# A four-layer block on one core: the feed-forward input split into f16 halves before a DMA transpose, the mean of x subtracted on DVE, and new order tables

## The chip, the cores and the metric

The kernel runs on one core of a Trainium2 chip. The core has TensorE (PE, with its weight loads shown apart as PEld), VectorE (DVE), ScalarE (ACT), GpSimd (POOL) and SyncE (SP), which here only issues DMA transfers. The metric is the device time of one execution in microseconds, lower is better. Before the change the median of three runs is 583.98 us (583.19 to 584.12).

## The reference, cut to what matters

The input x is [4, 1024, 256] in f32. Four sublayers follow one another, each as `x = x + layernorm(f(layernorm(x)))`:

```python
x = x + _layernorm(_L0_attn_ref(_layernorm(x, axis=-1), ...), axis=-1)   # a scan over the sequence (state space)
x = x + _layernorm(_L0_ffn_ref(_layernorm(x, axis=-1), ...), axis=-1)    # one linear layer 256 -> 256
x = x + _layernorm(_L1_attn_ref(_layernorm(x, axis=-1), ...), axis=-1)   # attention over 1024 positions
x = x + _layernorm(_L1_ffn_ref(_layernorm(x, axis=-1), ...), axis=-1)    # the feed-forward layer of this change
```

The last of them computes `h = x @ W_fc.T + gate * (x @ v.T @ fast_b.T @ u.T)`, `relu(h)` squared, and a second product back to 256, with ternary weights and 1024 hidden units.

## The kernel before, in words

A batch is 1024 rows, kept as eight tiles of 128 rows by 256 columns, and nearly every step works on a pair of tiles (j = 0 to 3). The sublayers have short names: l0 (scan), f0 (linear), a (attention), f1 (feed-forward). Products run in f16: an f32 operand is split into a high part (HI, the value rounded to f16) and a low part (LO, what is left), and three products of parts, or two where the other operand is exact in f16, are added up in PSUM.

The work of one batch has a front half (l0, f0, and the input of the attention with its products G and V) and a back half (scores, softmax, pv, wo, then f1). The program has three pieces. The `..._FIRST` tables run the preparation of the weights and the front of batch 0. The `..._STEPS` tables are the body of a loop that runs three times and holds the back of batch b together with the front of batch b+1. The `..._LAST` tables run the back of the last batch. Each engine has its own table, a list of steps "name.j" that it carries out strictly in that order; semaphores make a step wait for what it reads and for the buffers that it writes. So a step that waits holds up everything behind it in its engine's table. The SP queue has no table before: in each batch it issues the 16 DMA transposes of the softmax parts (for each j the HI part, then the LO part), then the load of a later batch, then the stores.

The input of the feed-forward layer is brought into columns in these steps, four times a batch: `a_res` (DVE) adds the attention's output to the residual, `f1_stat` (DVE, then POOL) gives the reciprocal deviation, `f1_norm` (DVE, L1289) writes the scaled tile in f32 to `xn_b`, `f1_xT` on PE transposes it with four f32 transposes of 128x128 (L671) into a PSUM bank of the ring `ps_T`, `f1_xT` on ACT copies the bank as HI part to `xT_b` (L953), and `f1_xT` on DVE subtracts to get the LO part (L1375). Then `low.0` (after pairs 0 and 1) and `low.1` (after 2 and 3) multiply `xT_b` with the small matrix vT, ACT and DVE split the result into three bf16 parts `tT`, and `fc.0` to `fc.3` and `fc.4` to `fc.7` need that `tT`. The steps pv, wo, f1_xT, low and proj use the two banks of `ps_T` in turn.

`l0_center` (ACT, L946) subtracts the mean of x in place, eight tiles a batch, before the residual of l0 is added.

Of the kernel before, what the change touches and what calls it, by code (L numbers as in the profile page):

```python
# [41 lines left out]
PE_STEPS = steps("""
    scores.0 scores.1 scores.2 l0_xT.0 l0_xT.1 scores.3 pv.0 l0_xT.2 l0_proj.0 l0_xT.3 scores.4 l0_proj.1 pv.1
    scores.5 wo.0 scores.6 pv.2 scores.7 pv.3 pv.4 wo.1 pv.5 l0_out.0 l0_out.1 wo.2 pv.6 l0_out.2 f1_xT.0 pv.7
    f1_xT.1 wo.3 low.0 f1_xT.2 l0_out.3 f0_xT.0 fc.0 fc.1 fc.2 f1_xT.3 f0_xT.1 fc.3 low.1 f0_out.0 f0_out.1 fc.4
    fc.5 f0_xT.2 fc.6 fc.7 f0_xT.3 proj.0 f0_out.2 proj.1 f0_out.3 proj.2 a_xT.0 a_xT.1 proj.3 a_xT.2 a_xT.3 G.0
    G.1 V.0 V.1
""")
PE_LAST = steps("""
    scores.0 scores.1 scores.2 scores.3 pv.0 pv.1 scores.4 scores.5 wo.0 scores.6 pv.2 pv.3 scores.7 pv.4 wo.1  # L50
    pv.5 wo.2 pv.6 f1_xT.0 pv.7 f1_xT.1 wo.3 low.0 fc.0 f1_xT.2 fc.1 f1_xT.3 fc.2 low.1 fc.3 fc.4 fc.5 fc.6 fc.7
    proj.0 proj.1 proj.2 proj.3
""")
ACT_FIRST = steps("""
    softplus_A.0 l0_xT.0 ssm_T.0 l0_center.0 w_hi.0 l0_xT.1 wo_T.0 rank_T.0 fc_sums.0 l0_xT.2 lin.0 qk_v.0 o_T.0
    u_T.0 l0_xT.3 pr_sums.0 l0_proj.0 l0_proj.1 abs.0 v_T.0 u_fast.0 exp.0 ln.0 dA.0 fc_T.0 ct.0 w_hi.1 fc_T.1
    l0_center.1 pr_T.0 pr_T.1 l0_center.2 pr_scales.0 u_sum.0 w_hi.2 l0_out.0 w_hi.3 l0_out.1 l0_out.2 l0_out.3
    l0_center.3 f0_xT.0 f0_xT.1 f0_out.0 f0_out.1 f0_xT.2 f0_xT.3 f0_out.2 w_hi.4 f0_out.3 a_xT.0 a_xT.1 a_xT.2
    a_xT.3 G.0 G.1 V.0 V.1
""")  # L60
ACT_STEPS = steps("""
    scores.0 p_hi.0 scores.1 l0_center.0 l0_xT.0 p_hi.1 l0_xT.1 l0_center.1 l0_center.2 scores.2 l0_xT.2 p_hi.2
    l0_proj.0 l0_xT.3 pv.0 scores.3 p_hi.3 l0_proj.1 scores.4 pv.1 abs.0 exp.0 p_hi.4 ln.0 wo.0 dA.0 scores.5
    ct.0 p_hi.5 pv.2 scores.6 p_hi.6 pv.3 pv.4 wo.1 scores.7 pv.5 p_hi.7 l0_out.0 wo.2 pv.6 l0_out.1 f1_xT.0
    pv.7 f1_xT.1 l0_out.2 wo.3 low.0 l0_center.3 l0_out.3 fc.0 f1_xT.2 f0_xT.0 fc.1 sq.0 fc.2 f1_xT.3 sq_hi.0
    f0_xT.1 sq_hi.1 low.1 sq.2 f0_out.0 fc.3 f0_out.1 sq_hi.2 fc.4 fc.5 sq_hi.3 sq.4 sq_hi.4 f0_xT.2 fc.6
    f0_xT.3 fc.7 sq.6 sq_hi.5 sq_hi.6 sq_hi.7 f0_out.2 f0_out.3 a_xT.0 a_xT.1 f1_norm_y.0 f1_norm_y.1 a_xT.2
    a_xT.3 G.0 G.1 V.0 V.1 f1_norm_y.2 f1_norm_y.3
""")
ACT_LAST = steps("""  # L70
    scores.0 p_hi.0 scores.1 p_hi.1 scores.2 p_hi.2 scores.3 p_hi.3 pv.0 pv.1 scores.4 wo.0 p_hi.4 pv.2 scores.5
    p_hi.5 pv.3 scores.6 pv.4 p_hi.6 wo.1 scores.7 pv.5 p_hi.7 wo.2 pv.6 f1_xT.0 pv.7 f1_xT.1 wo.3 low.0 fc.0
    f1_xT.2 sq.0 f1_xT.3 sq_hi.0 fc.1 fc.2 low.1 sq.2 sq_hi.1 sq_hi.2 fc.3 fc.4 sq.4 fc.5 sq_hi.3 sq_hi.4
    sq_hi.5 fc.6 fc.7 sq.6 sq_hi.6 sq_hi.7 f1_norm_y.0 f1_norm_y.1 f1_norm_y.2 f1_norm_y.3
""")
DVE_FIRST = steps("""
    l0_stat.0 ssm_norm.0 l0_norm.0 l0_stat.1 take.0 l0_norm.1 A_coef.0 l0_stat.2 l0_xT.0 l0_stat.3 l0_norm.2
    l0_xT.1 wo_center.0 l0_norm.3 w_lo.0 o_perm.0 v_norm.0 b_center.0 fc_scale.0 l0_xT.2 u_gate.0 lin_center.0
    o_center.0 l0_xT.3 biggest.0 fc_sign.0 pr_scale.0 big_diag.0 scales.0 delta.0 cum.0 pr_sign.0 num.0
    u_parts.0 rden.0 z.0 h_bound.0 s.0 w.0 v_parts.0 w_lo.1 xs.0 l0_res.0 f0_stat.0 h_one.0 l0_res.1 f0_stat.1  # L80
    h_scale.0 f0_norm.0 l0_res.2 f0_norm.1 l0_res.3 f0_xT.0 f0_stat.2 f0_xT.1 f0_stat.3 f0_norm.2 f0_norm.3
    f0_res.0 a_stat.0 f0_res.1 f0_xT.2 w_lo.2 f0_xT.3 a_stat.1 w_lo.3 a_norm.0 f0_res.2 w_lo.4 a_norm.1 a_stat.2
    f0_res.3 a_xT.0 a_stat.3 a_norm.2 a_xT.1 a_norm.3 a_xT.2 a_xT.3 G.0 G.1 V.0 V.1
# [12 lines left out]
""")
DVE_LAST = steps("""
    scores.0 scores.1 rinv.0 p_lo.0 p_lo.1 rinv.1 scores.2 scores.3 rinv.2 p_lo.2 rinv.3 pv.0 scores.4 pv.1
    rinv.4 p_lo.3 a_res.0 scores.5 p_lo.4 pv.2 scores.6 rinv.5 rinv.6 f1_stat.0 p_lo.5 pv.3 scores.7 pv.4 p_lo.6
    a_res.1 pv.5 f1_stat.1 f1_norm.0 p_lo.7 f1_norm.1 rinv.7 a_res.2 pv.6 f1_xT.0 pv.7 f1_xT.1 f1_stat.2  # L100
    f1_norm.2 low.0 a_res.3 f1_stat.3 f1_norm.3 f1_xT.2 f1_xT.3 sq_lo.0 low.1 sq_lo.1 sq_lo.2 sq_lo.3 sq_lo.4
    sq_lo.5 proj.0 sq_lo.6 sq_lo.7 f1_ystat.0 proj.1 f1_ystat.1 proj.2 f1_ystat.2 proj.3 f1_ystat.3
# [1454 lines left out]
```

## Time and profile before

| | us |
|---|---|
| median of three runs | 583.98 |
| the profiled execution, its own time | 585.86 |
| its span in the trace | 584.0 |
| prologue up to the first product of the attention | 100.67 |
| each of the three rounds of the loop | 123.13, 124.98, 121.06 |
| last piece | 101.66 |
| PE busy / DVE busy / ACT busy over the span | 501.3 / 437.5 / 355.1 |

The rounds are cut where the first `scores` product of a batch starts. A busy PE here counts matmuls that overlap in the pipeline: the duration of one is longer than the distance between the starts of two.

### The profile page before, as it was taken

How to read it: one execution, taken by the hardware profiler on the slowest of the kernel's cores; microseconds unless marked ns; L12 is line 12 of the kernel's file. 1: busy time of each engine (PE TensorE's matmuls, PEld its weight loads, DVE VectorE, ACT ScalarE, POOL GpSimd, SP SyncE). 2: the span in 40 equal slices, each digit the busy share in tenths (PEclk: the TensorE clock that was granted, in tenths of full speed). 3: DMA queues.
4: the chain of work that ended last, by engine and by line, in shares of the span. 5: the costliest groups of instructions: out<-in, count | busy, mean ns of one | idle time of the engine just before them, and what ended most of it. 6: DMA issues, size and time to landing. Idle time of an engine off the chain costs nothing.

```text
span 584.0 us, 9697 instructions
## 1 busy us (share of the span) xinstructions
PE 501.3 (86%) x3222; PEld 342.3 (59%) x3222; DVE 437.5 (75%) x1047; ACT 355.1 (61%) x691; POOL 225.0 (39%) x380
## 2 busy tenths in 40 slices
...
DMA packets 76303, 29.54 MB, mean 51 GB/s; under 512 B 70482, under 2 KB 72932, under 8 KB 76260
## 3 DMA queue, kind: packets, MB, share of 16 engines
...
q14 instruction: 12, 0.10, 0.1%
...
## 4 chain that ended last, share of the span: by engine, by line
PE 56%; DVE 20%; ACT 10%; issue 8%; DMA 2%; POOL 2%; SPq 1%; POOLq 0%; DVEq 0%; ACTq 0%
PE ps_S L663 24%; PE ps_T L663 12%; PE ps_F L663 6%; DVE nmax L1405 3%; PE ps_T L769 3%; PE ps_F L671 3%; DVE pre L1335 2%; PE ps_F L716 2%; PE ps_T L773 2%; DVE p_part L1390 2%; DMA pT<-p_part 2%; ACT pr L971 1%; DVE st_l L1273 1%; DVE on L1416 1%; PE ps_T L671 1%
## 5 line engine op out<-in xcount | busy, mean ns | idle before, releaser
L663 PE MATMUL ps_S<-xT_a,gT 128*128 128x512 f16 x384 | 87.5, 379 | 6.7 <-issue 5.0
L663 PE MATMUL ps_S<-xT_b,t_fc 128*128 128x512 f16 x256 | 68.7, 392 | 3.7 <-DVE tT L1401 3.7
L663 PEld LDWEIGHTS ps_S<-xT_a,gT 128*128 128x128 f16 x384 | 36.8, 98 | 49.4 <-issue 6.5
L769 PE MATMUL ps_T<-vv,pT 128*128 128x256 f16 x512 | 61.2, 273 | 2.9 <-DVE on L1416 2.9
L663 PE MATMUL ps_T<-t_pr,r 128*128 128x256 f16 x512 | 58.0, 273 | 0.2 <-DVE r L1432 0.2
L769 PEld LDWEIGHTS ps_T<-vv,pT 128*128 128x128 f16 x512 | 49.7, 98 | 12.9 <-DVE on L1416 3.9
L663 PEld LDWEIGHTS ps_T<-t_pr,r 128*128 128x128 f16 x512 | 50.0, 98 | 6.5 <-issue 0.7
L971 ACT ACTIVATE pr<-ps_S,nmax,c_qk 128x1024 f32<-128x1024 f32 x32 | 38.4, 1200 | 25.2 <-DVE nmax L1408 25.1
L671 PE MATMUL ps_F<-ident,xn_f 128*128 128x128 f32 x192 | 32.8, 305 | 17.8 <-DVE xn_f L1286 8.3
L1405 DVE TENSOR_REDUCE nmax<-ps_S 128x1 f32<-128x1024 f32 x32 | 38.8, 1213 | 9.3 <-PE ps_S L663 9.3
L898 ACT ACTIVATE xn_f<-ps_F 128x256 f32<-128x256 f32 x64 | 24.1, 386 | 35.6 <-PE ps_F L716 19.3
L663 PEld LDWEIGHTS ps_S<-xT_b,t_fc 128*128 128x128 f16 x256 | 25.4, 100 | 33.3 <-issue 7.6
L1489 POOL TENSOR_TENSOR ve_ay<-power_ay,eps_ay 128x2 f32<-128x2 f32 x16 | 7.0, 439 | 97.7 <-ACT xn_b L898 97.7
L1390 DVE TENSOR_TENSOR p_part<-pr,p_part 128x1024 f16<-128x1024 f32 x32 | 38.9, 1216 | 2.6 <-ACT p_part L978 2.6
L671 PEld LDWEIGHTS ps_F<-ident,xn_f 128*128 128x128 f32 x192 | 24.5, 156 | 25.4 <-issue 13.4
L1011 ACT ACTIVATE pr<-ps_S,sc_rl 128x512 f32<-128x512 f32 x48 | 30.3, 690 | 13.9 <-PE ps_S L663 13.7
L985 ACT ACTIVATE on<-ps_T,rinv 128x256 f16<-128x256 f32 x32 | 14.9, 470 | 36.4 <-PE ps_T L773 30.4
L773 PE MATMUL ps_T<-vv,pT 128*128 128x256 f16 x256 | 33.2, 273 | 3.2 <-DMA pT<-p_part 3.2
L1432 DVE TENSOR_TENSOR r<-pr,r 128x1024 f16<-128x1024 f32 x24 | 29.7, 1256 | 6.2 <-ACT r L1021 5.7
L978 ACT ACTIVATE p_part<-pr 128x1024 f16<-128x1024 f32 x32 | 33.6, 1050 | 0.9
L1524 POOL TENSOR_TENSOR pr<-pr 128x1024 f32<-128x1024 f32 x12 | 22.8, 1902 | 21.8 <-ACT pr L1011 21.8
L663 PE MATMUL ps_F<-w_lin,xT_f 128*128 128x256 f16 x192 | 29.7, 302 | 0.0
...
## 6 DMA issues: line engine op xcount, KB each, us to landing
...
pT<-p_part SPq DMA_TRANSPOSE x64, 3.2
...
```

The costliest lines, as they stand in the source:

```text
L663: last = pe.matmul(dst, lhsT, rhs, start=(n == 0), stop=(n == len(terms) - 1))
L671: last = pe.transpose(bank[:, k * D + t * P:k * D + (t + 1) * P], xn[:, tile, k * P:(k + 1) * P], ident[:, :])
L769: pe.matmul(out, pT[:, j % 2, HI, q, :], vv[:, r, q, :], start=(q == 0 and r == HI), stop=False)
L773: last = pe.matmul(out, pT[:, j % 2, LO, q, :], vv[:, HI, q, :], start=False, stop=(q == 7))
L898: last = act.activation(junk[:, t, :], bank[:, h * D:(h + 1) * D], ACT.Square, scale=1.0 / 16, accum_out=power[kind][:, t:t + 1])
L971: act.activation(pr[:, j % 2, :], S_bank(s).rearrange("p a n -> p (a n)"), ACT.Exp, bias=nmax[:, j:j + 1], scale=c_qk[:, 0:1], accum_out=r ...
L978: act.activation(p_part[:, j % 2, HI, :], pr[:, j % 2, :], ACT.Copy).then_inc(p_hi, 1)
L1011: last = act.activation(rl(j)[:, i * 512:(i + 1) * 512], S_bank(s)[:, i, :], ACT.Relu, scale=sc_rl[:, f:f + 1])
L1390: dve.tensor_tensor(p_part[:, j % 2, LO, :], pr[:, j % 2, :], p_part[:, j % 2, HI, :], ALU.subtract).then_inc(p_lo, 1)
L1405: dve.tensor_reduce(nmax[:, j:j + 1], S_bank(s).rearrange("p a n -> p (a n)"), AX_X, ALU.max, negate=True).then_inc(max_ready, 1)
L1432: dve.tensor_tensor(hidden(LO, j), squares(j), hidden(HI, j), ALU.subtract).then_inc(r2_ready, 1)
L1524: pool.tensor_tensor(rl(j), rl(j), rl(j), ALU.mult) \
```

## The change

The feed-forward input is no longer transposed on PE. ACT writes the HI part in f16 straight from the residual with the scale (`f1_hi`), DVE the LO part (`f1_lo`), both in natural layout and side by side in the room of `xn_b`, and one DMA transpose on SP (`f1_tr`) brings both parts of a pair, 128x1024 f16, into `xT_b`. For that the three column buffers `xT_f`, `xT_a` and `xT_b` get a new layout, `[P, 4, 2, KD, 256]`: pair first, then part. A product that reads 512 columns of them now reads two pieces of 256. `l0_center` moves from ACT to DVE. SP gets tables of its own. All tables are written anew; `f1_norm` and `f1_xT` are no longer in them (the f1_xT code remains but is not called).

```diff
+SP_STEPS = steps("""
+    p_hi.0 p_lo.0 p_hi.1 p_hi.2 p_lo.1 p_lo.2 p_hi.3 p_lo.3 p_hi.4 p_lo.4 p_hi.5 p_lo.5 p_hi.6 p_lo.6 p_hi.7
+    p_lo.7 f1_tr.0 f1_tr.1 f1_tr.2 f1_tr.3 load.0 store.0 store.1
+""")
...
+BY_DMA = ("f1",)
...
-        xT_b = sb("xT_b", [P, 2, KD, S], F16)
+        xT_b = sb("xT_b", [P, 4, 2, KD, 256], F16)
...
+        def parts(buf, j):
+            return buf[:, 2 * j:2 * j + 2, :].rearrange("p t d -> p (t d)").bitcast(F16) \
+                      .rearrange("p (l k t c) -> p l k t c", l=2, k=KD, t=2)
...
+                if step in ("l0_tr", "f0_tr", "a_tr", "f1_tr"):
+                    kind = step[:-3]
...
+                    sp.wait_ge(split[kind], b * 4 + j + 1)
+                    sp.dma_start_transpose(xT[:, j].rearrange("p l k (t c) -> p (l k t) c", t=2),
+                                           parts(xn, j).rearrange("p l k t c -> p (l k t c)")) \
+                      .then_inc(xT_in[kind][j], 16)
...
                 if step == "low":
-                    T_wait(b, s, [("f1_xT", 2 * j), ("f1_xT", 2 * j + 1)])
-                    product(T_bank(s)[0:6 * r16, :], [(vT[:, l, k, :], xT_b[:, r, k, j * 512:(j + 1) * 512])
+                    if "f1" in BY_DMA:
+                        T_wait(b, s)
+                        landed(b, "f1", (2 * j, 2 * j + 1))
+                    else:
+                        T_wait(b, s, [("f1_xT", 2 * j), ("f1_xT", 2 * j + 1)])
+                    product(T_bank(s)[0:6 * r16, :], [(vT[:, l, k, :], xT_b[:, 2 * j:2 * j + 2, r, k, :])
                                                  for k in range(KD) for l, r in PARTS]).then_inc(T_full, 1)
...
+                if step in ("l0_hi", "f0_hi", "a_hi", "f1_hi"):
+                    kind = step[:-3]
...
+                    act.wait_ge(rstd_ready[kind], b * 4 + j + 1)
...
+                    for h, t in slots(kind, j):
+                        last = act.activation(parts(xn, j)[:, HI, :, h, :], kd(x[:, t, :]), ACT.Copy,
+                                              scale=rs[kind][:, t:t + 1])
+                    last.then_inc(upper[kind], 1)
...
-                if step == "l0_center":
-                    act.wait_ge(normed["l0"], b * 4 + j + 1)
-                    for t in pair_tiles("l0", j):
-                        last = act.activation(xin[:, t, :], xin[:, t, :], ACT.Identity, bias=nm["l0"][:, t:t + 1])
-                    last.then_inc(l0_centered, 1)
...
+            def center(j):
+                for t in pair_tiles("l0", j):
+                    last = dve.tensor_scalar(xin[:, t, :], xin[:, t, :], mv["l0"][:, t, 0:1], None, ALU.subtract)
+                last.then_inc(l0_centered, 1)
+
+            def lower(b, kind, x, xn, j):
+
+                dve.wait_ge(upper[kind], b * 4 + j + 1)
+                for h, t in slots(kind, j):
+                    last = dve.scalar_tensor_tensor(out=parts(xn, j)[:, LO, :, h, :], in0=kd(x[:, t, :]),
+                                                    scalar=rs[kind][:, t:t + 1], in1=parts(xn, j)[:, HI, :, h, :],
+                                                    op0=ALU.mult, op1=ALU.subtract)
+                last.then_inc(split[kind], 1)
```

What moves is shown at three places. The first is PE in the loop, around the end of the pv products. A step pv is a row of 16 and a row of 8 (`ps_T<-vv,pT`); x4 of `ps_T<-ident,xn_b` is one f1_xT, x12 of `ps_T<-w_o,on` is one wo, `ps_T<-xT_b,vT` is low, `ps_F<-wo_ssm,xs` is l0_out. Before:

```order
L671 MATMUL ps_T<-ident,xn_b 128x128 x4
L769 MATMUL ps_T<-vv,pT 128x256 x16
L773 MATMUL ps_T<-vv,pT 128x256 x8
L681 REGISTER_ALU
L731 REGISTER_ALU
L671 MATMUL ps_T<-ident,xn_b 128x128 x4
L663 MATMUL ps_T<-w_o,on 128x256 x12
L681 REGISTER_ALU
L663 MATMUL ps_T<-xT_b,vT 96x512 x6
```

The same stretch of PE in the changed kernel:

```order
L817 MATMUL ps_T<-vv,pT 128x256 x16
L821 MATMUL ps_T<-vv,pT 128x256 x8
L714 REGISTER_ALU
L758 MATMUL ps_F<-wo_ssm,xs 128x256 x2
L722 ISA
L696 MATMUL ps_T<-xT_b,vT 96x512 x6
L714 REGISTER_ALU
L696 MATMUL ps_T<-w_o,on 128x256 x12
```

The transposes are gone, low.0 stands ahead of wo.3 and not behind it, and l0_out.2 comes behind pv.7 and not ahead of pv.7.

The second place is the queue of SP at the end of a loop round; `pT<-p_part` are the softmax transposes p_hi.7 and p_lo.7. Before:

```order
L500 DMA_TRANSPOSE pT<-p_part 128x8x128
L503 DMA_TRANSPOSE pT<-p_part 128x8x128
L450 DMA xin<-in_L_attn_x 128x1024 x2
L490 DMA out<-xb 128x512 x4
L500 DMA_TRANSPOSE pT<-p_part 128x8x128
```

And in the changed kernel:

```order
L530 DMA_TRANSPOSE pT<-p_part 128x8x128
L534 DMA_TRANSPOSE pT<-p_part 128x8x128
L544 DMA_TRANSPOSE xT_b<-xn_b 128x8x128 x4
L479 DMA xin<-in_L_attn_x 128x1024 x2
L519 DMA out<-xb 128x512 x4
```

The four new transposes stand behind all sixteen of the softmax and ahead of the load of x.

The third place is DVE in the prologue, up to the step xs (`xs<-ct,delta`), for which the first l0_out on PE waits. Before (the three instructions that end with `u_parts` stand directly ahead of the first row here):

```order
L1335 RECIPROCAL pre<-pre 128x512
L1339 TENSOR_TENSOR bt<-bt,pre 128x512
L1249 TENSOR_SCALAR hb<-hb 128x8
L1252 TENSOR_TENSOR hb<-hb,sc_fc 128x8
L1254 TENSOR_REDUCE hb<-hb 128x1
L1342 SCALAR_TENSOR_TENSOR delta<-ones_n,bt 128x512
L1345 COPY carry_s<-delta 64x1
L1348 SCALAR_TENSOR_TENSOR delta<-delta,carry_s,ct 128x512
L1228 CAST vT<-gT 128x96 x2
L1232 TENSOR_TENSOR vT<-gT,vT 128x96 x2
L1220 SCALAR_TENSOR_TENSOR w_lin<-pr,big,w_lin 128x512
L1353 TENSOR_TENSOR xs<-ct,delta 64x512 x2
```

In the changed kernel:

```order
L1420 RECIPROCAL pre<-pre 128x512
L1424 TENSOR_TENSOR bt<-bt,pre 128x512
L1427 SCALAR_TENSOR_TENSOR delta<-ones_n,bt 128x512
L1430 COPY carry_s<-delta 64x1
L1433 SCALAR_TENSOR_TENSOR delta<-delta,carry_s,ct 128x512
L1438 TENSOR_TENSOR xs<-ct,delta 64x512 x2
L1295 SCALAR_TENSOR_TENSOR t_rest<-p_part,take,t_rest 96x1024
L1298 CAST p_part<-t_rest 96x1024
L1300 SCALAR_TENSOR_TENSOR u_parts<-p_part,take,t_rest 96x1024
```

The preparation of u, h, vT and w_lin, which stood ahead of xs or between its steps, now stands behind it. On ACT the copies of u_fast (three of 96 or 16 rows by 1024) likewise move from ahead of the chain exp, ln, ct, dA to behind it.

## Rows read from the trace of the kernel before

**Rows 1.** Busy time by stretch: stretch, its length, then busy us and instructions.
```profile
core 0: us, PE busy (x) PEld busy (x) DVE busy (x) ACT busy (x) POOL busy (x), PEclk, DMA share, GB/s
0.00:100.67 100.67, 61.41 (x251) 43.09 (x252) 75.47 (x225) 50.77 (x115) 34.22 (x66) 0.66 0.19 59
113.17:236.30 123.13, 113.25 (x778) 78.44 (x777) 100.87 (x235) 82.14 (x160) 52.01 (x87) 1.00 0.23 48
361.28:482.34 121.06, 113.26 (x777) 78.51 (x778) 99.10 (x234) 80.11 (x157) 54.67 (x90) 1.00 0.22 44
482.34:584.00 101.66, 85.77 (x574) 56.07 (x572) 58.04 (x115) 56.70 (x95) 29.44 (x47) 0.96 0.28 58
```
**Rows 2.** Timeline of PE, first loop round: start, us, line, operation, count, [idle before].
```profile
168.83 0.60 PE L671 MATMUL ps_T<-ident,xn_b 128*128 128x128 f32 x4
169.27 1.91 PE L769 MATMUL ps_T<-vv,pT 128*128 128x256 f16 x16
...
171.89 0.60 PE L671 MATMUL ps_T<-ident,xn_b 128*128 128x128 f32 x4
173.14 1.49 PE L663 MATMUL ps_T<-w_o,on 128*128 128x256 f16 x12 [0.65 <-DVE on L1416]
174.79 1.50 PE L663 MATMUL ps_T<-xT_b,vT 128*96 128x512 f16 x6 [0.16 <-DVE xT_b L1375]
177.58 0.65 PE L671 MATMUL ps_T<-ident,xn_b 128*128 128x128 f32 x4 [1.30 <-DVE xb L1304]
...
179.55 1.03 PE L663 MATMUL ps_S<-xT_b,t_fc 128*128 128x512 f16 x4
```
**Rows 3.** Groups by line and shape: count | busy us, mean ns of one | idle before.
```profile
L663 PE MATMUL ps_S<-xT_a,gT 128*128 128x512 f16 x384 | 87.5, 379 | 6.7 <-issue 5.0 <-ACT pr L971 1.7
...
L996 ACT ACTIVATE xn_b<-xn_b,nb_f1y,rs_f1y 128x256 f32<-128x256 f32 x32 | 16.8, 592 | 9.0 <-POOL nb_f1y L1500 9.0
L1416 DVE SCALAR_TENSOR_TENSOR on<-ps_T,rinv,on 128x256 f16<-128x256 f32 x32 | 15.4, 480 | 13.5 <-ACT on L985 12.9
...
L946 ACT ACTIVATE xin<-xin,nm_l 128x256 f32<-128x256 f32 x32 | 14.1, 501 | 0.0
...
L1375 DVE TENSOR_TENSOR xT_b<-ps_T,xT_b 128x512 f16<-128x512 f32 x16 | 11.0, 688 | 12.1 <-ACT xT_b L953 12.0
...
L671 PE MATMUL ps_T<-ident,xn_b 128*128 128x128 f32 x64 | 9.8, 276 | 4.4 <-DVE xb L1304 4.4
...
L1289 DVE TENSOR_SCALAR xn_b<-xb,rs_f 128x256 f32<-128x256 f32 x32 | 9.8, 348 | 3.9 <-POOL rs_f L1491 3.9
...
L953 ACT ACTIVATE xT_b<-ps_T 128x512 f16<-128x512 f32 x16 | 9.6, 598 | 1.8 <-PE ps_T L671 1.8
```
**Rows 4.** Issue to landing of the 64 softmax transposes, from their tile's view.
```profile
DMA to landing us min/median/max: 3.0/3.2/4.7
```
**Rows 5.** Timeline of the SP queue, first loop round: the last softmax transpose.
```profile
166.28 1.33 SPq L503 DMA_TRANSPOSE pT<-p_part  x1
```
**Rows 6.** Timeline of PE, last piece: low.0 and fc.0.
```profile
533.74 1.46 PE L663 MATMUL ps_T<-xT_b,vT 128*96 128x512 f16 x6
537.99 1.65 PE L663 MATMUL ps_S<-xT_b,t_fc 128*128 128x512 f16 x4 [2.79 <-DVE tT L1401]
```
**Rows 7.** Timeline of ACT, last piece: the relu of fc.0.
```profile
542.03 1.26 ACT L1011 ACTIVATE pr<-ps_S,sc_rl 128x512 f32<-128x512 f32 x2 [6.20 <-PE ps_S L663]
```
**Rows 8.** Timeline of DVE, prologue: u_parts begins, its successor, vT, xs.
```profile
50.38 1.27 DVE L1238 SCALAR_TENSOR_TENSOR t_rest<-p_part,take,t_rest 96x1024 f32<-96x1024 bf16 x1
...
53.61 3.34 DVE L1335 RECIPROCAL pre<-pre 128x512 f32<-128x512 f32 x1
...
60.24 0.32 DVE L1228 CAST vT<-gT 128x96 f16<-128x96 f32 x2
...
61.61 1.38 DVE L1353 TENSOR_TENSOR xs<-ct,delta 64x512 f32<-64x512 f32 x2
```
**Rows 9.** Timeline of PE, prologue: the first l0_out.
```profile
63.09 3.77 PE L716 MATMUL ps_F<-wo_ssm,xs 65*128 65x256 f32 x8 [4.43 <-issue]
```

More of the change, by code:

```diff
@@ L40 @@
     a_xT.3 G.0 G.1 V.0 V.1
 """)
[L42 to L83, printed above, removed]
@@ L96 @@
 """)
 DVE_LAST = steps("""
[L98 to L102, printed above, removed]
+    scores.0 scores.1 p_lo.0 p_lo.1 scores.2 rinv.0 scores.3 scores.4 rinv.1 rinv.2 p_lo.2 rinv.3 pv.0 pv.1
@@ L103 @@
+    scores.5 p_lo.3 a_res.0 rinv.4 pv.2 p_lo.4 scores.6 scores.7 rinv.5 p_lo.5 pv.3 f1_stat.0 pv.4 p_lo.6
+    a_res.1 f1_stat.1 pv.5 rinv.6 f1_lo.0 p_lo.7 f1_lo.1 a_res.2 f1_stat.2 pv.6 rinv.7 pv.7 f1_lo.2 low.0
+    a_res.3 f1_stat.3 f1_lo.3 sq_lo.0 low.1 sq_lo.1 sq_lo.2 sq_lo.3 sq_lo.4 sq_lo.5 proj.0 sq_lo.6 sq_lo.7
+    f1_ystat.0 proj.1 f1_ystat.1 proj.2 f1_ystat.2 proj.3 f1_ystat.3
 """)
```

235 lines of the change are left out of this document (161 added, 74 removed).

## The prediction

> **What bounds the kernel now.** I read the busy time by stretch first. In each of the three loop rounds PE is busy 113.25 of 123.13 us, DVE 100.87 and ACT 82.14 (first and last round in [rows 1]); so a round is bound by PE's order and the waits in it. The prologue is different: PE is busy 61.41 of 100.67 us and DVE 75.47, with long dependent chains on DVE. In the last piece PE is busy 85.77 of 101.66 us. Next I read PE's timeline where the changed steps stand. The starts of neighbours give the true price of a step: an f1 transpose takes 169.27 - 168.83 = 0.44 us, although one of its matmuls is listed with 276 ns; a pv takes 171.89 - 169.27 = 2.62 us [rows 2, 3]. The third transpose of the round waits 1.30 us for `xb`: it needs the PSUM bank of wo.3, which a_res.3 on DVE sets free [rows 2]. From the start of wo.3 to that moment it is 177.58 - 173.14 = 4.44 us; I use this below as the price of "a wo's bank comes free". The last readings are those of the DMA transposes: 3.2 us from issue to landing at the median, 3.0 to 4.7 [rows 4], and 1.33 us of the SP queue for one issue [rows 5].
>
> **The loop, part by part.** Removed from PE: four transposes of 0.44, 1.76 us a round, and the wait of 1.30: 3.06 us together. Where that stall goes, low.0 is what is late next, so I place it. pv.7 ended at 171.89; without the transpose ahead of it, 171.45. l0_out.2 only changes sides of pv.7. The queue gives the other bound: the last softmax transpose was issued at 166.28 [rows 5], f1_tr.0 and f1_tr.1 behind it take two issues of 1.33, so f1_tr.1 goes out at 168.94 and lands at 172.1 with 3.2 us [rows 4]. Hence low.0 at about 172.1 in place of 174.79 [rows 2], with no room left on the DMA side. fc.0 needs tT, which in the last piece comes 537.99 - 533.74 = 4.25 us after the start of low.0 [rows 6]; wo.3, which now stands behind low.0, and l0_out.3 fill most of that. So fc.0 starts at 176.35 in place of 179.55: 3.2 us earlier. Two small items cancel: f0_xT.0 moves behind fc.0 and f1_xT.3 falls away further on. low.1 has four fc steps between itself and low.0, some 8 us, and its transposes are covered by them.
>
> Two things cost. wo.0 now stands behind scores.7, and only pv.2 (2.62 us) lies between it and pv.3, which uses the same bank; of the 4.44 us a wo's bank needs, wo itself about 1.3, so some 0.5 us is uncovered. But the scores are then through earlier, so I count 0 to 0.5. DVE: out go 8 x 348 (f1_norm) and 4 x 688 ns, in come 8 f1_lo and 8 centers. f1_lo is not in the trace; its nearest rows are the 128x256 tensor_scalar with 348 and the subtraction with a scale out of PSUM with 480, which has the same three operands, so I take 480. A center is a tensor_scalar in SBUF, 348 [rows 3]. That is 3.84 + 2.78 - 2.78 - 2.75 = +1.1 us a batch, between nothing and 1.1; DVE has a fifth of the round free, so I put 0.2 of it on the path. ACT loses 8 x 501 and 4 x 598 ns and gains eight f1_hi between 501 and 592 [rows 3]: 1.7 to 2.4 us less. The cover for f1_hi is that ACT is idle a third of the round; gone, it would cost its 1.0 us a pair. Sum for a round: -3.2 + 0.2 = **-3.0 us**, three rounds -9.0. The bounds are -1.8 (only PE's own time goes, new waits eat the rest) and -4 (the scores stage also gets denser).
>
> **The last piece.** low.0 moves ahead of wo.3 (about 1.3) and loses two transposes (0.88): 533.74 - 2.2 = 531.5, and fc.0 follows 4.25 later, 535.8 in place of 537.99 [rows 6]: -2.2. Two more transposes stood between the fc steps: -0.9. I take **-3.0**. The bound of 0: ACT's table now puts f1_hi.3 ahead of the relu of fc.0, so a late a_res.3 holds the relu, which runs at 542.03 today [rows 7], and with it the bank of fc.2. The other bound is -4, if the relu comes at once. In this piece f1_tr.0 also stands ahead of p_lo.7 in the queue, 1.33 us, which the first two thirds of pv.7 hide.
>
> **The prologue.** PE's first l0_out starts at 63.09, right after xs on DVE (61.61 + 1.38) [rows 8, 9]. The u_parts steps, 53.61 - 50.38 = 3.23 us, and vT with w_lin, 61.61 - 60.24 = 1.37 us, move behind xs [rows 8]; one center of two instructions, 0.7 us, comes ahead of it. The other centers fall where DVE waits. So xs, and with it l0_out, comes 3.23 + 1.37 - 0.7 = **3.9 us** earlier. What could take that cover away: the copies of u_fast on ACT now stand behind exp, ln, ct and dA, and PE's weight transposes wait for them; if these end at 63 still, the gain is 0. The other end is -5, if delta starts earlier too.
>
> **The sum** is -9.0 - 3.0 - 3.9 = -15.9 us against the profiled execution's 585.86 us (span 584.0 and 1.9 around it), which gives 570.0. That execution is 1.9 above the median of the runs, 583.98, so the forecast for a median is **568.1 us**. With all lower ends (-5.4, 0, 0) it is 578.6, with all upper ends (-12, -4, -5) it is 563.
>
> **Rivals.** *A: the new order gives nothing of its own.* PE is rid of 16 transposes, 4 x 1.76 = 7.0 us (the group of x64 matmuls and their starts, [rows 2, 3]), but xs is no earlier in effect, and the uncovered part of wo.0's bank, low.0's wait on the landing and the like fill what the 1.30 leaves. For it speaks that every round has many short waits which a new table redistributes; against it that xs visibly ends the wait of l0_out. Time: 583.98 - 7.0 = 577.0.
>
> *B, the slower side: the transposes land late.* Place: low.0, where PE has nothing else to do, as the table has no room there. Every us of landing above 3.2 moves fc.0 by one us, in all four batches. From 3.2 + 15.9/4 = 7.2 us on, the whole gain is gone; at 10 us it is 4 x 6.8 = 27 us against 15.9, some 595. For it speaks that four transposes now follow the last two of the softmax without a pause and that the store and load traffic shares the engines; against it that the DMA engines are busy 0.23 of a round [rows 1], and that the longest of 64 landings, of the same 128x1024 f16, is 4.7 [rows 4], which would cost 6 us in all. The Trainium skill has a rule on this side: its page "VectorE: DVE Perf Modes", section "Rules for kernel authors", says to transpose 128x128 on TensorE if a PSUM destination will do, and "The three transpose paths" gives 1309 ns for a block by DMA and 390 ns on TensorE. Eight blocks would then take 10.5 us, an estimate from that page, and the sum would come out at some 597 us. The trace does not agree: eight blocks land in 3.2 us [rows 4], 0.4 us a block.
>
> *C: two pieces cost the reads.* Products now read 512 columns in two pieces of 256. No row shows such a read; bounds are 0, as a matmul of 512 columns has one steady duration of 379 ns [rows 3], and any price that the strides might have. With 15.9 us / 384 = 41 ns on each scores matmul alone nothing would be left: about 584. I take 0.
>
> **How the numbers follow.** Forecast 0.66, A 0.20, B 0.09, C 0.05. A difference under 0.2% (1.2 us) cannot be told from no change here. Forecast and A are faster: 0.86. C lies mostly within 0.2%, 0.04, its rest and B are slower: 0.10. The range takes in the forecast's own bounds, 563 to 578.6, with two us more on the fast side and one on the slow side for what profile and runs differ by: 561 to 580; what is left out is B and C, some 0.14.
>
> **What would show it.** Right: four starts of a DMA transpose to `xT_b` per batch, landing in about 3.2 us; low.0 within 1 us of the end of l0_out.2; fc.0 about 63 us after the first scores of a round, in place of 66; rounds of about 120 us; the first l0_out at about 59. Wrong: a wait "DMA xT_b" of several us ahead of low (B), a scores matmul above 379 ns (C), the first l0_out still at 63, or new waits of PE on `xb` and `on` that add up to more than a us a round (A).

## The result, and the profile after

The changed kernel takes 566.17 us (median of four runs, 564.18 to 567.61) against 583.59 us before; the ratio is 0.9706 with a 95% interval of 0.9674 to 0.9738. That is 17.4 us less; 15.9 less was forecast. The profiled execution took 567.61 us, its span is 565.8.

By stretch, in the columns of [rows 1], the changed kernel's windows are these. The rounds again run from the first scores of a batch to those of the next; the first window ends at the first G.

```profile
0.00:95.17 95.17, 61.02 (x250) 41.45 (x251) 76.54 (x233) 47.76 (x107) 35.66 (x66) 0.69 0.20 62
108.26:228.16 119.90, 111.63 (x762) 76.59 (x761) 102.13 (x239) 80.45 (x155) 49.62 (x87) 1.00 0.28 58
228.16:348.69 120.53, 111.81 (x760) 76.63 (x761) 101.53 (x239) 80.77 (x157) 52.28 (x90) 1.00 0.28 62
348.69:467.46 118.77, 111.65 (x761) 76.76 (x761) 101.04 (x238) 79.21 (x154) 52.07 (x89) 1.00 0.25 51
467.46:565.80 98.34, 82.57 (x558) 53.67 (x556) 56.42 (x111) 58.36 (x99) 28.60 (x48) 0.98 0.37 73
```

| | before | after | difference |
|---|---|---|---|
| start to the first scores | 113.17 | 108.26 | -4.9 |
| three rounds | 123.13, 124.98, 121.06 | 119.90, 120.53, 118.77 | -3.2, -4.5, -2.3 |
| last piece | 101.66 | 98.34 | -3.3 |

The place that the prediction spoke of most, PE at the end of pv in the first round, answers to [rows 2]:

```profile
163.03 1.91 PE L817 MATMUL ps_T<-vv,pT 128*128 128x256 f16 x16
164.78 1.04 PE L821 MATMUL ps_T<-vv,pT 128*128 128x256 f16 x8
165.65 1.20 PE L758 MATMUL ps_F<-wo_ssm,xs 65*128 65x256 f32 x4
166.69 1.46 PE L696 MATMUL ps_T<-xT_b,vT 128*96 128x512 f16 x6
167.99 1.47 PE L696 MATMUL ps_T<-w_o,on 128*128 128x256 f16 x12
169.30 1.20 PE L758 MATMUL ps_F<-wo_ssm,xs 65*128 65x256 f32 x4
170.85 1.04 PE L696 MATMUL ps_S<-xT_b,t_fc 128*128 128x512 f16 x4 [0.35 <-DVE tT L1486]
```

From pv.7 to fc.0 PE stands still for 0.35 us only. Low.0 starts as soon as l0_out.2 is through, and wo.3 and l0_out.3 fill the time in which tT is made.

The new operations, by groups, stand at the prices taken from the nearest rows ([rows 3]):

```profile
L696 PE MATMUL ps_S<-xT_a,gT 128*128 128x512 f16 x384 | 86.6, 379 | 5.5 <-issue 4.3 <-ACT pr L1028 1.2
...
L974 ACT ACTIVATE xn_b<-xb,rs_f 128x256 f16<-128x256 f32 x32 | 14.5, 500 | 12.9 <-POOL rs_f L1576 12.9
...
L1359 DVE SCALAR_TENSOR_TENSOR xn_b<-xb,rs_f,xn_b 128x256 f16<-128x256 f32 x32 | 14.0, 479 | 3.3 <-ACT xn_b L974 3.3
...
L696 PE MATMUL ps_T<-xT_b,vT 128*96 128x512 f16 x48 | 11.7, 379 | 0.6 <-DMA xT_b<-xn_b 0.6
...
L1352 DVE TENSOR_SCALAR xin<-xin,mv_l 128x256 f32<-128x256 f32 x32 | 9.4, 344 | 0.0
```

f1_hi takes 500 ns (501 to 592 were the bounds), f1_lo 479 (480), a center 344 (348). A matmul that reads two pieces of 256 columns takes 379 ns, as before. The sixteen DMA transposes of the feed-forward input, from the view of their tile:

```profile
DMA to landing us min/median/max: 3.0/3.2/4.0
```

### The profile page after: what moved, and what is told of

Same layout as the page of the kernel before. It is cut to its first block, busy times and chain, and to the rows that moved or that the text cites. A ratio compares the mean times of both kernels' runs of the same rounds, so it can differ in the third digit from the quotient of the medians.

```text
span 565.8 us, 9550 instructions
## 1 busy us (share of the span) xinstructions
PE 491.8 (87%) x3158; PEld 332.6 (59%) x3158; DVE 441.5 (78%) x1063; ACT 349.7 (62%) x675; POOL 218.2 (39%) x380
## 3 DMA queue, kind: packets, MB, share of 16 engines
q1 hardware_dynamic: 93156, 33.13, 26.8%
## 4 chain that ended last, share of the span: by engine, by line
PE 68%; DVE 12%; ACT 8%; issue 5%; DMA 2%; POOL 2%; SPq 2%; POOLq 0%; ACTq 0%; DVEq 0%
PE ps_S L696 32%; PE ps_T L696 14%; PE ps_F L696 6%; PE ps_T L817 6%; PE ps_F L704 3%; PE ps_F L758 3%; PE ps_T L821 3%; DVE pre L1420 2%; DMA r<-in_L_ffn_w_fc 1%; DVE xT_a L1404 1%; DVE tT L1486 1%; DVE t_rest L1480 1%; DVE nmax L1490 1%; DMA pT<-p_part 1%; ACT t_part L1058 1%
## 5 line engine op out<-in xcount | busy, mean ns | idle before, releaser
L696 PE MATMUL ps_S<-xT_b,t_fc 128*128 128x512 f16 x256 | 65.8, 378 | 6.4 <-DVE tT L1486 5.4
L1028 ACT ACTIVATE pr<-ps_S,nmax,c_qk 128x1024 f32<-128x1024 f32 x32 | 38.4, 1201 | 26.8 <-DVE nmax L1493 21.7
L696 PEld LDWEIGHTS ps_S<-xT_b,t_fc 128*128 128x128 f16 x256 | 24.2, 97 | 35.8 <-DVE tT L1486 5.0
L696 PE MATMUL ps_S<-xT_a,m_qk 128*128 128x512 f16 x96 | 24.0, 411 | 6.5 <-DVE xT_a L1404 6.5
```

The costliest lines, as they stand in the source:

```text
L696: last = pe.matmul(dst, lhsT, rhs, start=(n == 0), stop=(n == len(terms) - 1))
L1028: act.activation(pr[:, j % 2, :], S_bank(s).rearrange("p a n -> p (a n)"), ACT.Exp, bias=nmax[:, j:j + 1], scale=c_qk[:, 0:1], accum_out=r ...
```

## The experiments

Each is one of the two kernels with the edit shown; "steps" in a diff are the tables. Times are medians.

**1. The prologue alone, DVE's part.**

```diff
 DVE_FIRST of the kernel before
-  num.0 u_parts.0 rden.0 z.0 h_bound.0 s.0 w.0 v_parts.0 w_lo.1 xs.0 l0_res.0
+  num.0 rden.0 z.0 s.0 w.0 xs.0 u_parts.0 h_bound.0 l0_res.0
```

(v_parts, w_lo.1, h_one and h_scale follow further back. On PE, h_T and h_B move from ahead of l0_out.0 and l0_out.3 to behind l0_out.3 and f0_out.1.)

> The kernel before, of the change only this: in the prologue the DVE steps u_parts, h_bound, v_parts and w_lo.1 stand behind xs (h_T, h_B, h_one, h_scale follow them back). ACT's order stays. Theory (DVE's order carries the prologue's gain): the reciprocal starts when bt and PE's pre allow it, about 50.4 in place of 53.61, and 1.6 us more fall out between it and xs, so the first l0_out comes 4.8 us earlier, at 58.3, and the time is 583.6 - 4.8 = 578.8. Rival 1 (my own sum of 3.9 us): l0_out at 59.2, 579.7. Rival 2 (the moved steps hold something else up later, PE's h_T or the second f0_out): l0_out early but the first G less than 2 us earlier than 100.67, 582 or more.

Measured 579.69 us against 583.63 (ratio 0.9925, 0.9900 to 0.9950): -3.9 us. The subtraction ahead of the chain (the step pr_sign) in the kernel before, then in this kernel that row, the reciprocal and xs:

```profile
46.56 2.45 DVE L1169 SCALAR_TENSOR_TENSOR r<-r,prs,xT_b 128x1024 f32<-128x1024 f32 x2
```

```profile
48.31 2.45 DVE L1169 SCALAR_TENSOR_TENSOR r<-r,prs,xT_b 128x1024 f32<-128x1024 f32 x2
...
52.13 3.34 DVE L1335 RECIPROCAL pre<-pre 128x512 f32<-128x512 f32 x1
...
58.53 1.38 DVE L1353 TENSOR_TENSOR xs<-ct,delta 64x512 f32<-64x512 f32 x2
```

From the reciprocal to xs it is 6.40 us in place of 8.00 in [rows 8]. In this execution the subtraction starts 1.75 us later than in the one before, although the steps ahead of it are the same. From its start to xs it is 10.22 us in place of 15.05, which is 4.83 us less. The rows thus give the theory's 4.8 and the time gives the 3.9 of rival 1.

**2. The prologue alone, with ACT's part.** To the former comes:

```diff
 ACT_FIRST
-  v_T.0 u_fast.0 exp.0 ln.0 dA.0 fc_T.0 ct.0
+  v_T.0 exp.0 ln.0 ct.0 dA.0 u_fast.0 fc_T.0
 DVE_FIRST
-  scales.0 delta.0 cum.0 pr_sign.0 num.0
+  delta.0 cum.0 scales.0 num.0 pr_sign.0
```

> The former with ACT's part too: exp, ln, ct and dA ahead of u_fast, num directly behind cum and scales. Theory (ACT's chain adds the half us that the DVE order alone cannot give): l0_out at 57.8, the time 0.5 us below the former, 578.3. Rival 1 (ACT's chain is what makes the early reciprocal possible at all): the former gives 1 to 2 us only and this one 5.3. Rival 2 (u_fast late holds PE's weight transposes and through them l0_out): the time 1 us or more above the former.

Measured 578.11 us (ratio 0.9896, 0.9855 to 0.9937): -5.5 us. The reciprocal follows the subtraction after 2.39 us in place of 3.82:

```profile
48.22 2.48 DVE L1169 SCALAR_TENSOR_TENSOR r<-r,prs,xT_b 128x1024 f32<-128x1024 f32 x2
...
50.61 3.35 DVE L1335 RECIPROCAL pre<-pre 128x512 f32<-128x512 f32 x1
```

So the prologue's order is worth about 5.5 us by the time. By the rows, xs now follows the start of the subtraction after 8.80 us in place of 15.05: 4.8 us less by the order of run 1, and 1.4 more by this edit. The second part needs both tables: with exp, ln, ct and dA early on ACT, num runs on DVE ahead of the subtraction and no longer between it and the reciprocal. The intervals of the two times overlap, so this split is shown by the rows rather than by the times.

**3. The feed-forward input back on PE, the new orders kept.**

```diff
-BY_DMA = ("f1",)
+BY_DMA = ()
 PE_STEPS
-  pv.6 pv.7 l0_out.2 low.0 wo.3 l0_out.3 fc.0 fc.1 f0_xT.0 fc.2 fc.3
+  pv.6 f1_xT.0 pv.7 l0_out.2 f1_xT.1 low.0 wo.3 l0_out.3 fc.0 f1_xT.2 fc.1 f0_xT.0 fc.2 f1_xT.3 fc.3
```

(On ACT, DVE and SP the steps f1_hi, f1_lo, f1_tr are replaced in the same manner.)

> The changed kernel with the feed-forward input again transposed on PE (f1_norm, f1_xT on PE, ACT and DVE, no f1_tr), all other new orders kept, low.0 ahead of wo.3 as well. Theory (the DMA route itself carries the loop's gain): 4 x 1.76 us of PE come back and a wait of about 1.3 us a batch for a bank, 566.2 + 4 x 3 = 578. Rival 1 (only PE's own 7.0 us count, the rest is the new order): 573. Rival 2 (the new order carries it, the transposes fit into waits): 569 or less.

Measured 595.99 us (ratio 1.0227, 1.0158 to 1.0295): 29.8 us above the changed kernel and 12.4 above the kernel before. All three theories were far too low. PE's waits, us in total, times, longest:

```profile
PE ps_T L698 <- DVE xT_b L1462: 9.7, 7, 1.7
PE ps_S L698 <- DVE tT L1488: 9.0, 7, 2.0
```

Neither wait is of that size with the DMA route (xT_b 0.6 us, tT 5.4 us in all). These two waits and PE's 7.0 us of transposes make up 19.7 of the 26.8 us between the two profiled executions; what the rest is stays open. The new orders are made for the DMA route; with transposes put back into them, DVE's copies out of PSUM are late at seven of the eight low steps. The placing of the put-back steps was mine, so this shows that route and order belong together, not what the best order for PE would give. The DMA route with the whole of the old order was not run; run 7 comes nearest to it.

**4. The mean of x on ACT again, in the changed kernel.**

```diff
 ACT_FIRST, ACT_STEPS
+  l0_center.0 l0_center.1 l0_center.2 l0_center.3
 DVE_FIRST, DVE_STEPS
-  l0_center.0 l0_center.1 l0_center.2 l0_center.3
```

> The changed kernel with the mean of x subtracted on ACT as before (8 x 501 ns a batch on ACT, 8 x 344 ns off DVE), at about the places of the kernel before. Theory (the centers cost DVE 0.2 us a round on the path and ACT has room): 566.2 - 0.6 = 565.6, no difference that can be told. Rival (ACT is the engine without room around the softmax, so taking 4 us a batch off it is part of the gain): ACT's exp and HI steps come later, 1 us or more a round, 569 to 572.

Measured 566.07 us (ratio 0.9686, 0.9636 to 0.9737): no difference from the changed kernel.

**5. On ACT in the prologue alone.** The edit is the former, in the two FIRST tables only.

> The changed kernel with the mean subtracted on ACT in the prologue alone, on DVE in the loop. With it on ACT everywhere the profile showed the first G at 91.62 in place of 95.17 and the three rounds 3.8 us longer together. Theory (the centers belong on ACT in the prologue, where DVE is the bound, and on DVE in the loop): 566.2 - 2 to 3.5 = 563. Rival (the early G was chance, as loads land at different times in each execution, and l0_out's place is set by the chain to xs): within 0.7 us of 566.2.

Measured 566.52 us (ratio 0.9692, 0.9658 to 0.9725). The rival holds: with the same prologue as run 4 the first G comes at 93.49, and in seven profiled executions with the changed kernel's prologue it comes anywhere from 92.85 to 95.86. The early G of run 4 does not come back with its prologue and shows in neither time. Moving the mean to DVE neither costs nor brings anything that these runs can tell.

**6. Each transpose in two issues.**

```diff
-   sp.dma_start_transpose(xT[:, j].rearrange("p l k (t c) -> p (l k t) c", t=2),
-                          parts(xn, j).rearrange("p l k t c -> p (l k t c)"))
+   for l in (HI, LO):
+       sp.dma_start_transpose(xT[:, j, l].rearrange("p k (t c) -> p (k t) c", t=2),
+                              parts(xn, j)[:, l].rearrange("p k t c -> p (k t c)"))
```

> The changed kernel with each f1_tr as two DMA transposes of half the size, the HI part and then the LO part, so that eight issues of about 1.3 us stand in the queue in place of four. In the trace of the changed kernel f1_tr.1 is issued at 283.89 and low.0 starts at 287.25, some 0.2 us behind the landing. Theory (every us that the landing comes later moves low.0 and fc.0, my rival B's mechanism): low.0 1.1 us later in each round and low.1 1.3 us later in the last piece, 4 to 5 us in all, 570.5. Rival (there is cover, a half-size transpose lands that much sooner): 566 to 567.

Measured 574.35 us (ratio 0.9823, 0.9790 to 0.9857), 8.2 us more. Low.0 and low.1 now wait for the landing, here from PE's timeline and from its waits in the second round:

```profile
290.86 1.47 PE L697 MATMUL ps_T<-xT_b,vT 128*96 128x512 f16 x6 [0.75 <-DMA xT_b<-xn_b]
```

```profile
PE ps_T L697 <- DMA xT_b<-xn_b: 2.0, 2, 1.3
```

Low.0 comes 0.94 us later in the round, low.1 and the first proj 2.4 us, the last piece takes 2.28 us more. The theory's mechanism is right. Its size was too small, as I had counted one of the two places in each round where a landing is awaited.

**7. wo.3 ahead of low.0 again, in the changed kernel.**

```diff
 PE_STEPS, PE_LAST, ACT_STEPS, ACT_LAST
-  low.0 wo.3
+  wo.3 low.0
```

> The changed kernel with wo.3 ahead of low.0 again, on PE and ACT, in the loop and the last piece. Theory (low.0's new place ahead of wo.3 carries 1.3 us of the 3.2 a round): fc.0 1.0 to 1.3 us later in each round, while the last piece is set by the chain from wo.3 over a_res.3 and f1_tr.3 to low.1 and gets 0 to 1.3 us shorter: 566.2 + 3.5 - 0.7 = 569. Rival (the place is worth nothing, wo.3 and l0_out.3 fill the wait for tT in either order): 566.

Measured 574.68 us (ratio 0.9822, 0.9784 to 0.9859), 8.5 us more, three times what the theory said. In the second round fc.0 waits 1.77 us for tT in place of 0.35 and comes 1.65 us later; in the last piece, which the theory had shorter, the wait is 2.79 us, the rows behind it are slow, and the piece is longer:

```profile
294.53 1.04 PE L696 MATMUL ps_S<-xT_b,t_fc 128*128 128x512 f16 x4 [1.77 <-DVE tT L1486]
...
528.84 1.87 PE L696 MATMUL ps_S<-xT_b,t_fc 128*128 128x512 f16 x4 [2.79 <-DVE tT L1486]
```

**8. low.0 ahead of wo.3 in the kernel before.**

```diff
 PE_STEPS of the kernel before
-  f1_xT.1 wo.3 low.0 f1_xT.2 l0_out.3 f0_xT.0 fc.0 fc.1
+  f1_xT.1 low.0 wo.3 l0_out.3 f0_xT.0 fc.0 f1_xT.2 fc.1
```

(ACT and DVE follow; PE_LAST likewise without moving f1_xT.2.)

> The kernel before with low.0 ahead of wo.3 on PE, ACT and DVE, the f1 transposes still on PE (the third one moved behind fc.0, as its bank is now low.0's). Put back to the old order in the changed kernel, this cost 8.5 us. Theory (low.0 can only be early when its input comes by DMA: here it follows the last transpose and its two copies, which wo.3 covered until now): low.0 waits 1.3 us, wo.3 and a_res.3 come as much later, 583.6 to 586. Rival (the order is worth its 1.6 us a round with either route): 578 or less.

Measured 584.73 us against 583.74 (ratio 1.0030, 1.0001 to 1.0059). The swap that is worth 8.5 us with the DMA route is worth nothing with PE's transposes in this placing, as low.0 then stands waiting for the copies:

```profile
301.63 1.50 PE L663 MATMUL ps_T<-xT_b,vT 128*96 128x512 f16 x6 [2.30 <-DVE xT_b L1375]
```

**9. wo.0 ahead of scores.7 again, in the changed kernel.**

```diff
 PE_STEPS
-  scores.6 scores.7 wo.0 pv.2
+  scores.6 wo.0 scores.7 pv.2
```

> The changed kernel with wo.0 ahead of scores.7 in the loop, as before the change (one step of PE's table moved). In the changed kernel pv.3 waits 1.45 us a round for wo.0's bank. Theory (the wait is on the path and was the price of the new place): 3 x 1.4 us less, 562. Rival (the round is held by the DVE chain to f1_lo.1 and the landing of f1_tr.1, which comes 0.2 us ahead of low.0): the wait goes, another of the same size stands before low.0 or behind scores.7, within 0.5 us a round of 566.2, 565 to 567.

Measured 571.39 us (ratio 0.9766, 0.9729 to 0.9803): 5.2 us more, outside of both expectations. wo.0 now waits for `on`, which DVE makes late in the new order, and the rows behind the wait are slow (a wo takes 1.47 us elsewhere, a scores of 12 matmuls 2.75):

```profile
258.88 2.51 PE L696 MATMUL ps_T<-w_o,on 128*128 128x256 f16 x12 [2.60 <-DVE on L1501]
261.19 3.43 PE L696 MATMUL ps_S<-xT_a,gT 128*128 128x512 f16 x12
```

**10. pv.2 ahead of wo.0, in the changed kernel.**

```diff
 PE_STEPS, PE_LAST (ACT: wo.0 behind pv.2; DVE: a_res.0 behind pv.2)
-  wo.0 pv.2
+  pv.2 wo.0
```

> The changed kernel with pv.2 ahead of wo.0 on PE, ACT and DVE, so that pv.3 uses the bank of pv.2 and not that of wo.0, whose release took 1.45 us too long in each round. Theory (PE's waits between the scores and low.0 are on the path, as the chain over DVE follows them): the wait goes, 1 us a round, 563. Rival (f1_tr.1 lands 0.2 us ahead of low.0 and DVE sets when it can be issued, so a wait ahead of low.0 takes its place; a_res.0 2.6 us later makes it worse): 566 to 569.

Measured 570.12 us (ratio 0.9765, 0.9731 to 0.9798), 4 us more, some 1 us above the rival's range. The wait for wo.0's bank is gone, and two others on `on` have taken its place, of which the second is 1.0 us longer than it was:

```profile
266.87 1.92 PE L817 MATMUL ps_T<-vv,pT 128*128 128x256 f16 x16 [1.49 <-DVE on L1501]
...
273.92 1.27 PE L696 MATMUL ps_T<-w_o,on 128*128 128x256 f16 x10 [1.64 <-DVE on L1501]
```

**11. The relu of fc.0 ahead of f1_hi.3 in the last piece.**

```diff
 ACT_LAST
-  f1_hi.3 fc.0 sq.0 sq_hi.0 fc.1 fc.2 low.1 sq_hi.1 sq.2
+  fc.0 f1_hi.3 fc.1 sq.0 sq_hi.0 fc.2 sq_hi.1 low.1 sq.2
 PE_LAST
-  fc.2 low.1 fc.3
+  fc.2 fc.3 low.1
```

> The changed kernel with another order in the last piece alone: ACT carries out the relu of fc.0 ahead of f1_hi.3 and that of fc.1 ahead of the squares, and PE has fc.3 ahead of low.1. In the changed kernel fc.2 waits 1.08 us for the relu of fc.0, which f1_hi.3 holds, and low.1 then 0.58 for the landing. Theory (the last piece is held by the chain wo.3, a_res.3, f1_hi.3, f1_lo.3, f1_tr.3, low.1, tT, fc.4, so the wait that I priced as a bound costs nothing): fc.2 without wait, but fc.4 where it is, 566. Rival (the wait for the relu is on the path): 1.1 us less, 565.

Measured 567.54 us (ratio 0.9732, 0.9707 to 0.9757): no gain. The waits of fc.2 and low.1 are gone, and fc.4 waits 2.79 us for tT instead, again with slow rows behind it. It waited 0.63 us in the changed kernel; the other 2.16 us are the time of fc.3, which no longer stands between low.1 and fc.4:

```profile
531.59 1.02 PE L696 MATMUL ps_S<-xT_b,t_fc 128*128 128x512 f16 x4 [2.79 <-DVE tT L1486]
...
532.67 1.79 PE L696 MATMUL ps_S<-xT_b,t_fc 128*128 128x512 f16 x4
```

**12. PE kept at work in the prologue's waits.** The slow rows behind long waits in runs 7, 9 and 11 led to a last kernel: the changed one, with transposes of the identity that nobody reads.

```diff
 PE_FIRST
+  warm.7 ahead of l0_out.2, warm.4 of f0_xT.0, warm.6 of f0_xT.3, warm.4 of a_xT.0, warm.8 of a_xT.1, warm.5 of G.0
...
+                if step == "warm":
+                    for i in range(j):
+                        pe.transpose(ps_T[:, 0, 256:384], ident[:, :], ident[:, :])
+                    return
```

> The changed kernel with 34 transposes of the identity matrix, whose result nobody reads, put on PE into the waits of the prologue between the second l0_out and the first G (4 to 8 of them at six places). Behind such waits the changed kernel's profile shows a granted clock of 0.63 to 0.76 between 56 and 95 us, and its first G and V take 13.1 us in place of 10.5. Theory (the waits let the clock fall, and the part of the prologue after l0_out is paid at the lower level): 2 to 4 us less, 563. Rival 1 (DVE sets this part, so a faster PE only waits longer, except in G and V): 1 to 2.5 us less. Rival 2 (the clock does not follow such fillers, or they hold the real steps up): 566 to 567.

Measured 557.57 us (ratio to the kernel before 0.9555, 0.9530 to 0.9579; five runs, 557.33 to 558.99): 8.6 us below the changed kernel, more than any of the theories said; the slowest of the five is 5.2 us below the fastest of the changed kernel's four. First the changed kernel, then this one, by stretch; the last window of each is from the first G to the first scores, and the third number from the end is the granted clock:

```profile
70.00:82.00 12.00, 9.59 (x47) 6.80 (x48) 9.54 (x36) 5.17 (x15) 3.58 (x8) 0.64 0.01 2
82.00:95.17 13.17, 7.30 (x41) 5.05 (x40) 10.55 (x33) 4.55 (x13) 5.47 (x13) 0.76 0.21 80
95.17:108.26 13.09, 13.09 (x73) 7.45 (x74) 3.80 (x5) 3.19 (x5) 0.00 (x0) 0.80 0.00 0
```

```profile
70.00:82.00 12.00, 10.13 (x74) 7.68 (x73) 10.26 (x39) 6.14 (x18) 5.09 (x12) 0.89 0.01 1
82.00:91.73 9.73, 4.71 (x36) 3.60 (x35) 8.61 (x24) 3.23 (x8) 4.31 (x10) 1.00 0.30 108
91.73:102.23 10.50, 10.50 (x72) 6.82 (x73) 3.80 (x5) 3.19 (x5) 0.00 (x0) 1.00 0.01 2
```

The granted clock is at its full level from 82 us on, G and V take 10.50 us in place of 13.09, and the first scores start at 102.23 in place of 108.26. How much of these 6 us the fillers bring is open within wide bounds: in seven profiled executions with the changed kernel's prologue (the changed kernel and runs 3, 6, 7, 9, 10 and 11) the first scores start anywhere from 103.41 to 108.86. In two of the seven, runs 3 and 11, G and V take 10.50 and 10.51 us at a granted clock of 1.00 without any filler. The loop also got 4.9 us shorter (118.10 for each round, 354.3 against 359.2 in sum), and that comes from another place. If the loop's 4.9 us hold for the median too, some 4 us are left for the fillers, an estimate. Here are the first scores of the second round in the changed kernel, and then in this one:

```profile
228.16 2.55 PE L696 MATMUL ps_S<-xT_a,gT 128*128 128x512 f16 x11 [1.66 <-issue]
231.20 2.98 PE L696 MATMUL ps_S<-xT_a,gT 128*128 128x512 f16 x13 [0.49 <-issue]
```

```profile
220.33 5.35 PE L700 MATMUL ps_S<-xT_a,gT 128*128 128x512 f16 x24
```

Behind the loop's turn the changed kernel's PE waits 1.66 and 0.49 us for nothing that the profile shows, and 1.63 and 0.51 at the next turn: 4.3 of the 4.9 us. This wait stands in the profile of the kernel before and in all of the others, with 3.9 to 5.3 us in all, and in this kernel alone it is absent. Why is not shown. In the program, what differs for the loop is only that PE's part ahead of it is longer. Of the experiments this is also the only one on its chip; the kernel before took 581.73 to 585.07 us there, no less than elsewhere, but the changed kernel did not run on it. The Trainium skill, page "Runtime: NRT & Kernel Launch", section "Instruction fetch mechanics", says that a taken branch to a target outside of the window of code held on chip forces a fetch before execution goes on. That would fit a wait at the loop's turn that depends on where the body lies; no run here tried it by itself.

## Why the prediction was right, and which steps missed

**The sum.** -15.9 us was forecast and -17.4 measured. Between the two profiled executions the terms came out as -4.9 for the prologue (-3.9 forecast), -10.0 for the loop (-9.0) and -3.3 for the last piece (-3.0), together the 18.2 us by which these two differ (585.86 - 567.61). All three were somewhat low, and each has a step in it that went otherwise than I said.

**The loop** came out near its sum, in part by luck. Low.0 starts 2.6 us earlier behind the first scores in the third round (forecast 2.7) and fc.0 3.2 us earlier, as forecast. Ahead of fc.0, four PE transposes of 0.44 us are gone from the third round (three of the feed-forward input and f0_xT.0, which now stands behind it), and PE's waits fall from 6.1 to 4.6 us. That the waits would fall was right; which of them was not.

- The first step that missed is wo.0's bank, 0 to 0.5 us "uncovered" in the sum: pv.3 waits 1.45 us for it. So the wait of 1.30 us for `xb`, which the sum took out, is back at another place. What makes up for it are two waits in the kernel before that the sum did not name, and that are gone in the changed kernel. The lines are from its third round:

```profile
378.94 0.65 PE L671 MATMUL ps_F<-ident,xn_f 128*128 128x128 f32 x4 [0.58 <-DVE xT_f L1319]
...
415.11 1.05 PE L773 MATMUL ps_T<-vv,pT 128*128 128x256 f16 x8 [1.06 <-DMA pT<-p_part]
```

- "With no room left on the DMA side" held, with 0.2 us to spare: f1_tr.1 is issued at 283.89 in the second round, lands some 3.1 us later, and low.0 starts at 287.25. Run 6 shows what a later landing costs.
- The second step that missed is "two small items cancel" and that low.1's transposes are covered: of the 3.2 us at fc.0 0.9 are given back before the next G, which gains 2.3 in the third round. Behind low.1 there is one f0_out ahead of fc.4 where there were two, and PE waits 0.73 us for tT; and one f0_xT more stands behind low.1, 0.44 us.

The wait for wo.0's bank, and that of fc.4, which was not in the sum:

```profile
265.53 1.92 PE L817 MATMUL ps_T<-vv,pT 128*128 128x256 f16 x16 [1.45 <-DVE xb L1376]
...
425.25 1.04 PE L696 MATMUL ps_S<-xT_b,t_fc 128*128 128x512 f16 x4 [0.73 <-DVE tT L1486]
```

Runs 9 and 10 took the first of these waits away and got slower, so neither of these two orders saves it. In the second round of the kernel before, the first fc rows are slow (1.91 and 1.60 us in place of 1.03), which costs that round 1.75 us against its neighbours up to proj. Without this the loop's gain in the profiles is 8.2 us, 2.7 a round, below the 3.0 forecast and inside the bounds of 1.8 to 4.

**The last piece** came out at the forecast size by other means than the sum had. fc.0 is 2.2 us earlier, as forecast. Behind it the bound that I had set at zero gain came true: f1_hi.3 waits for its scale until 524.37, holds the relu, and fc.2 waits 1.08 us. Low.1 then waits for the landing, and fc.4 for tT (0.63 us, 0.89 before):

```profile
520.91 1.02 PE L696 MATMUL ps_S<-xT_b,t_fc 128*128 128x512 f16 x4 [1.48 <-DVE tT L1486]
...
526.48 1.04 PE L696 MATMUL ps_S<-xT_b,t_fc 128*128 128x512 f16 x4 [1.08 <-ACT pr L1068]
...
529.40 1.47 PE L696 MATMUL ps_T<-xT_b,vT 128*96 128x512 f16 x6 [0.58 <-DMA xT_b<-xn_b]
...
533.66 1.02 PE L696 MATMUL ps_S<-xT_b,t_fc 128*128 128x512 f16 x4 [0.63 <-DVE tT L1486]
```

What pays for these waits is TensorE's clock. In the kernel before, fc.0 stood behind an idle time of 2.79 us [rows 6], the granted clock from 537 to 545 us is 0.79, and fc.0's two halves took 3.84 us. In the changed kernel the idle time is 1.48 us, the granted clock from 519 to 527 us is 1.00, and they take 2.16 us. I had not counted that. The relu was not on the path: f1_hi.3 waited 4.07 us for its scale, and in run 11, with the relu ahead of it, fc.4 starts no earlier (66.65 us behind the piece's first scores, 66.20 in the changed kernel). The chain from wo.3 over f1_tr.3 to tT sets it.

**The prologue** is the term that was mis-sized: 3.9 us taken, about 5.5 measured by run 2. Run 1, DVE's order alone, has the time of my sum (-3.9 us), but not by its terms: the sum takes off 0.7 us for a center that run 1 does not have, so it would be 4.6 there, and the rows give 4.83. No cost of that center shows (runs 4 and 5). The step that failed is the choice among the bounds, "the other end is -5, if delta starts earlier too": delta starts at 40.64 in place of 44.69, as ACT has exp and ln ahead of u_fast, and with num ahead of the subtraction the reciprocal follows it 1.4 us sooner than in run 1, in run 2 and in the changed kernel alike:

```profile
47.54 2.48 DVE L1226 SCALAR_TENSOR_TENSOR r<-r,prs,xT_b 128x1024 f32<-128x1024 f32 x2
...
49.93 3.35 DVE L1420 RECIPROCAL pre<-pre 128x512 f32<-128x512 f32 x1
```

The fear that u_fast would hold PE did not come true; the first l0_out starts at 57.82 in place of 63.09.

**The rivals.** A, 577.0, is outside of the changed kernel's runs: the order does bring gains of its own, that of the prologue by itself (run 2), that of the loop only together with the DMA route (runs 3, 7 and 8). The sign that I gave for A, new waits on `xb` and `on` of more than a us a round, is there by its letter with the 1.45 us of pv.3; but with the old ones gone the waits on `xb` and `on` come to 3.17 us in the third round, against 2.90 before. B did not come true, with a longest landing of 4.0 us and one wait of 0.58 us; its mechanism is real (run 6). The Trainium skill's page "VectorE: DVE Perf Modes", section "The three transpose paths", gives 1309 ns for a block of 128x128 by DMA; eight blocks would take 10.5 us, an estimate from that figure. These transposes bring eight blocks in 3.2 us, so the measurement decides. The same page's section "Rules for kernel authors" prefers TensorE where a PSUM destination will do. Here it would not do by itself: PE's transpose took two copies out of PSUM and a bank with it, and the changed kernel takes 566.17 us against 583.59. C is refuted by the unchanged 379 ns.
